# Two graph attention layers in float32 on one core: the second chunk's queries and keys kept whole, a respaced slot table, five stack copies a head, and own slot tables for the opening

## The chip, the cores and the metric

The kernel runs on one core of one Trainium2 chip. The metric is the device time in microseconds (us) of that core, the median of the runs. The engines' names in the profile: PE is the matrix engine and PEld its weight loads, DVE the vector engine, ACT the scalar engine, POOL the general engine, SP the one that issues copies (its queue is SPq).

## The reference

For each of 16 graphs of 512 tokens and 256 features, two attention layers, each with a layer norm and a ReLU ahead of it and the input added behind it (cut to what matters):

```python
h = maximum(layernorm(x), 0); x = x + L0(h, adj)
h = maximum(layernorm(x), 0); x = x + L1(h, adj)
# L0, 4 heads of 64
sim = q @ k.T / 8; sim = where(adj, sim, -max); out = (softmax(sim) @ v) @ Wo + bo
# L1, 8 heads of 32
m = h @ map_w.T + map_b                  # per head: n = m / max(|m|, 1e-8)
q = m @ q_w.T + q_b;  k = m @ k_w.T + k_b
p = softmax(where(mask, -1e10, q @ k.T / sqrt(32))) * keep
a = (n @ n.T > 0.1) * p
out = relu((a @ gcn(h)) @ gcn_W.T / (a.sum() + 1))
```

## The kernel before

Work is cut into **units**: one head and one tile of 128 query rows, 128 x 512 weights. An X unit belongs to layer 0 (4 heads x 4 tiles = 16 a graph), a Y unit to layer 1 (32 a graph). The program is a list of **bodies**, k = -2 to 17, each of 48 **slots**; every engine walks the same list in its own program, and only semaphores tie them together. Eight times in a body the six slots hold units by the pattern Y Y X X Y Y. Body k holds the X units of graph k + 1 and the Y units of graph k - 1, so bodies 1 to 14 hold both kinds, bodies -1 and 0 X alone, bodies 15 and 16 Y alone; a slot whose unit does not exist is empty. "Slot 20" below is the place in a body, from 0.

A unit passes through the engines with fixed lags in slots. PE makes its scores (an X pair together), DVE masks them and takes the row's extreme (`mask_and_max`), ACT takes the exponential (`exp`), two slots later DVE selects by cosine for a Y unit (`select`; PE's `cosines` stand there too) or takes the reciprocal for an X unit, which POOL multiplies in (the L856 line). Five slots after its scores PE turns the weights (`turn_weights`), ACT copies them out, and six slots after a group of six has ended PE multiplies by the values (`times_values`, the task `pv`). Scores and cosines use four PSUM banks in rotation (`take_ring`): PE waits until the user four places back is done with its bank.

All other products are **fills** (table `FILLS`: task, graph relative to k, part, slot), PE work in two more PSUM banks used in turn, emptied by ACT or DVE: transposes of normed tokens (`h0_turn`, `h1_turn`, `n_turn`), projections (`q0`, `k0`, `v0`, `mv`, `q1`, `k1`), `out_proj`, `finish`. Float32 products run on pairs of a high and a low part. ACT copies a result to one of two `stage` buffers, and POOL makes the two parts (`take_parts`: a cast, L809, then a subtraction, L811); ACT can't fill a stage buffer until the parts of the one two before are taken. The rest stands in `STEPS_AT`: layer norm steps, masks, norms, `add_bo` (POOL adds a bias row to the kept input; DVE's emptying of `out_proj` waits for it).

The part halves of layer 1's `q1`, `k1` and `n_turn` go to one buffer `parts`, first for chunk 0 (heads 0 to 3), then for chunk 1. SP's `stack(g, c)` (L307 to L316) copies them into `stationary` and `moving`, four rows of each for four heads, 32 copies of 128 KB a chunk. `take_parts` for chunk 1 waits until all copies of chunk 0 have landed, since it overwrites their source. The walk of slots, `take_work`, `take_parts` and `stack` are the functions to follow. In the opening (bodies -2 to 0) the same table holds, with the three weight folds put in by `FOLD_AT`.

Of the kernel before, what the change touches and what calls it, by code (L numbers as in the profile page):

```python
# [61 lines left out]
SPLITS_AT = ((0, 42), (1, 42), (2, 43))  # L62
FOLD_AT = (("fold", FOLD_GCN, 24), ("fold_bias", FOLD_GCN_B, 26), ("fold", FOLD_Q, 28), ("fold", FOLD_K, 32),
           ("fold_bias", FOLD_QK_B, 36))
SPLIT_MAP_AT = 22


EMPTIES = {"v0": "act", "pv": "act", "out_proj": "dve", "mv": "dve", "finish": "dve", "fold_bias": "dve"}
SPLIT_TASKS = ("h0_turn", "q0", "k0", "h1_turn", "q1", "k1", "n_turn", "fold")
# [12 lines left out]
class Plan:  # L82


    def __init__(self, graphs):
# [821 lines left out]
```

## Time and profile before

| what | us |
|---|---|
| median of three runs | 1713.71 (1713.33 to 1718.16) |
| profiled execution, its own time | 1714.05 |
| its span | 1712.3 |
| PE busy / ACT / DVE / POOL | 1522.6 / 1179.9 / 1062.7 / 991.7 |
| share of PE busy | 89% |

The span runs from the first to the last instruction of the profiled execution; 1.75 us of its time lie around the span. An engine's busy time leaves out its waits.

### The profile page before, as it was taken

What the parts mean: (1) busy time and instruction counts of PE and PEld (TensorE: products, weight loads), DVE (VectorE), ACT (ScalarE), POOL (GpSimd) and SP (SyncE); (2) the same over time, 40 slices, a digit from 0 to 9 for tenths busy, and PEclk for the clock granted to TensorE, in tenths of its full rate; (3) what the DMA queues carried; (4) which work ended last, traced back from release to release, by engine and by line L of the source; (5) the groups of instructions that cost most, each with busy time, mean ns of one, the idle gap of its engine ahead of it and who ended that gap; (6) DMA issues with size and microseconds to landing.
All of it is one profiled execution on the core that took longest, in us unless ns stands there. A gap on an engine that the chain in (4) does not pass through costs nothing.

```text
span 1712.3 us, 40136 instructions
## 1 busy us (share of the span) xinstructions
PE 1522.6 (89%) x13612; PEld 1190.0 (69%) x13612; DVE 1062.7 (62%) x3383; ACT 1179.9 (69%) x2776; POOL 991.7 (58%) x1278
## 2 busy tenths in 40 slices
PE   3776999899899989989898999989899998988777
PEld 3554767677676767767686777767677776866655
DVE  1321575666666666676667666676766667666667
ACT  2442777776777777677777777777777767777566
POOL 5676566575656657565665756566575656653410
PEclk9897999999999999999999999999999999999989
DMA  4003232223233222323322232332223232222231
GB/s 123 2 25 120 102 112 112 80 98 109 100 136 112 107 82 98 112 100 136 112 112 84 99 103 100 137 112 112 87 94 105 100 136 112 112 72 110 93 132 53
DMA packets 95096, 173.04 MB, mean 101 GB/s; under 512 B 18608, under 2 KB 62128, under 8 KB 94896
## 3 DMA queue, kind: packets, MB, share of 16 engines
q1 hardware_dynamic: 94896, 170.49, 27.4%
q8 instruction: 112, 1.84, 0.5%
q14 instruction: 88, 0.72, 0.1%
HBM read 27.81 MB, written 8.39 MB: 21 GB/s over the span
## 4 chain that ended last, share of the span: by engine, by line
PE 50%; POOL 12%; issue 11%; SPq 10%; ACT 10%; DVE 5%; DMA 1%; POOLq 0%; DVEq 0%; ACTq 0%
PE work L399 14%; SPq L315 10%; PE turn L379 10%; PE work L457 5%; PE work L451 5%; ACT prob L697 4%; PE score L413 4%; PE score L425 4%; PE score L420 4%; PE work L535 3%; ACT prob_t L706 3%; POOL parts L811 3%; POOL parts L809 2%; PE work L379 2%; DVE prob L590 2%
## 5 line engine op out<-in xcount | busy, mean ns | idle before, releaser
L578 DVE CUSTOM_DVE_ANT_0 prob<-score,mask_sb 128x512 f32<-128x512 f32 x768 | 524.0, 685 | 409.1 <-PE score L420 274.5
L697 ACT ACTIVATE prob<-prob,row_min 128x512 f32<-128x512 f32 x768 | 559.2, 728 | 128.9 <-DVE row_min L578 128.5
L706 ACT COPY prob_t<-turn 128x512 f32<-128x512 f32 x768 | 447.6, 584 | 267.8 <-PE turn L379 265.5
L379 PE MATMUL turn<-ident,prob 128*128 128x128 f32 x3072 | 473.5, 277 | 42.2 <-POOL prob L856 31.5
L379 PEld LDWEIGHTS turn<-ident,prob 128*128 128x128 f32 x3072 | 377.9, 142 | 148.3 <-POOL prob L856 47.9
L590 DVE SCALAR_TENSOR_TENSOR prob<-score,prob 128x512 f32<-128x512 f32 x512 | 349.2, 685 | 14.7 <-PE score L425 13.9
L856 POOL TENSOR_SCALAR prob<-prob,inv 128x512 f32<-128x512 f32 x256 | 176.7, 695 | 183.5 <-DVE inv L586 175.9
L420 PE MATMUL score<-moving,stationary 128*128 128x512 f32 x512 | 242.0, 473 | 11.0 <-DVE row_min L578 11.0
L425 PE MATMUL score<-moving,stationary 128*128 128x512 f32 x512 | 220.4, 435 | 6.3 <-DVE row_min L578 3.1
L451 PE MATMUL work<-prob_t,v_sb 128*64 128x128 f32 x2048 | 141.4, 280 | 44.1 <-ACT prob_t L706 38.9
L413 PE MATMUL score<-k_parts,q_parts 64*128 64x512 f32 x1024 | 155.7, 422 | 20.1 <-DVE prob L590 18.4
L451 PEld LDWEIGHTS work<-prob_t,v_sb 128*64 128x64 f32 x2048 | 112.6, 138 | 70.2 <-issue 52.2
L697 ACT ACTIVATION_READ_ACCUMULATOR prob<-prob,row_min 128x1 f32 x768 | 148.9, 194 | 0.0
L457 PE MATMUL work<-prob_t,tok_v 128*32 128x128 f32 x4096 | 139.2, 277 | 10.0 <-ACT prob_t L706 9.8
L425 PEld LDWEIGHTS score<-moving,stationary 128*128 128x128 f32 x512 | 98.0, 192 | 55.7 <-issue 36.3
L413 PEld LDWEIGHTS score<-k_parts,q_parts 64*128 64x128 f32 x1024 | 89.5, 188 | 67.6 <-issue 49.9
L809 POOL CAST parts<-stage 128x512 fp32r<-128x512 f32 x96 | 58.8, 612 | 131.2 <-DMA moving<-parts 67.9
L811 POOL TENSOR_TENSOR parts<-stage,parts 128x512 fp32r<-128x512 f32 x96 | 123.2, 1283 | 7.9
L420 PEld LDWEIGHTS score<-moving,stationary 128*128 128x128 f32 x512 | 97.9, 191 | 42.8 <-issue 25.3
L457 PEld LDWEIGHTS work<-prob_t,tok_v 128*32 128x32 f32 x4096 | 104.9, 110 | 32.2 <-issue 22.9
L765 POOL TENSOR_SCALAR minus_mean<-mean_var 128x2 f32<-128x2 f32 x64 | 12.3, 193 | 198.3 <-DVE mean_var L608 198.0
L399 PE MATMUL work<-h_high,q_w 128*128 128x512 f32 x256 | 97.5, 422 | 6.6 <-POOL h_low L811 6.6
(94 smaller groups left out, 2221.5 us busy)
## 6 DMA issues: line engine op xcount, KB each, us to landing
stationary<-parts SPq DMA_DIRECT2D x512, 128.0 KB, 2.1
moving<-parts SPq DMA_DIRECT2D x512, 128.0 KB, 2.1
tok<-x_dram SPq DMA_DIRECT2D x16, 512.0 KB, 3.7
adj_raw<-adj_dram SPq DMA_DIRECT2D x32, 256.0 KB, 4.6
x_kept<-x_dram SPq DMA_DIRECT2D x16, 512.0 KB, 4.0
out_dram<-x_kept SPq DMA_DIRECT2D x16, 512.0 KB, 4.5
tok_v<-wq_dram SPq DMA_DIRECT2D x1, 256.0 KB, 4.2
tok_v<-wk_dram SPq DMA_DIRECT2D x1, 256.0 KB, 4.4
```

Source lines behind the costliest of these rows:

```text
L379: return nc.tensor.transpose(dst, src, ident[:, :])
L399: made = nc.tensor.matmul(dst, stat[a], mov[b], start=first and n == 0, stop=last and n == 2)
L413: made = nc.tensor.matmul(dst[:, :], q0_parts[rows, u.chunk, a, q], k0_parts[rows, u.chunk, b, :], start=n == 0, stop=n == 3)
L420: nc.tensor.matmul(banks[0][:, :], stationary[:, u.chunk, u.j, 0, q], moving[:, u.chunk, u.j, 1, :], start=True, stop=True).then_inc(score ...
L425: nc.tensor.matmul(dst[:, :], stationary[:, u.chunk, u.j, 1, u.tile * P:(u.tile + 1) * P], moving[:, u.chunk, u.j, 0, :], start=True, stop ...
L451: last = nc.tensor.matmul(dst[D0 * u.j:D0 * u.j + D0, 0:P], v0[:, c, u.head * D0:(u.head + 1) * D0], prob_t[:, u.n % TURN_RING, c, :], sta ...
L457: last = nc.tensor.matmul(dst[D1 * u.j:D1 * u.j + D1, P:2 * P], v1[u.graph % 2][:, c, u.head * D1:(u.head + 1) * D1], prob_t[:, u.n % TURN ...
L578: nc.vector.tensor_tensor_reduce(out=prob[:, r, :], in0=score_bank[plan.score_ring[u.n] % SCORE_BANKS][:, :], in1=(mask0, mask1)[layer][:, ...
L590: nc.vector.scalar_tensor_tensor(out=prob[:, r, :], in0=score_bank[plan.cos_ring[u.nth] % SCORE_BANKS][:, :], scalar=COS_MIN, in1=prob[:, ...
L697: nc.scalar.activation(prob[:, r, :], prob[:, r, :], ACT.Exp, bias=row_min[:, r:r + 1], scale=-1.0, accum_out=total).then_inc(exped, 1)
L706: nc.scalar.copy(prob_t[:, u.n % TURN_RING].rearrange("p c q -> p (c q)"), turn_bank[u.n % 2][:, :]).then_inc(turn_copied, 1)
L856: nc.gpsimd.tensor_scalar(prob[:, r, :], prob[:, r, :], inv0[:, col:col + 1], 1.0, ALU.mult, ALU.mult).then_inc(normed, 1)
```

## The change

1. The chunk 1 halves of `q1` and `k1` no longer pass through `stage`. ACT copies them whole, `q1` to a buffer of its own and `k1` to half of `tok1`, and POOL splits them at new steps `q1_parts`, `k1_parts` at slots 38 and 39; their fills stand at slots 27 and 30 instead of 37 and 38.
2. `FILLS` and `STEPS_AT` are respaced: `q0`, `k0` of chunk 0 from 45 and 46 to 37 and 39, of chunk 1 from 1 and 3 (next body) to 46 and 1, `h0_turn` from 40 and 42 to 33 and 34, layer 0's norm steps from 30 and 32 to 25 and 28, `add_bo` from 33 to 41.
3. `stationary` and `moving` become one tensor `stacks`, and `stack` issues five copies a head instead of eight: three of 256 KB, two of 128 KB, the same bytes.
4. Bodies -2, -1 and 0 get 12, 16 and 34 slots and tables of their own (`HEAD_SLOTS`, `HEAD_FILLS`, `HEAD_STEPS`), in which every slot of the first 16 holds an X unit; the folds are split by DVE.
5. Some small buffers share space (`sum0`, `norm2`, `qk_b_cols` are updated in place).

```diff
+HEAD_SLOTS = {-2: 12, -1: 2 * STEPS, 0: 34}
...
-    ("q1", 0, 0, 19), ("k1", 0, 0, 20), ("n_turn", 0, 0, 25), ("finish", -1, 0, 30),
-    ("q1", 0, 1, 37), ("k1", 0, 1, 38), ("n_turn", 0, 1, 39), ("h0_turn", 2, 0, 40), ("h0_turn", 2, 1, 42),
-    ("out_proj", 1, 0, 43), ("q0", 2, 0, 45), ("k0", 2, 0, 46),
+    ("q1", 0, 0, 20), ("k1", 0, 0, 22), ("n_turn", 0, 0, 25), ("q1", 0, 1, 27), ("k1", 0, 1, 30), ("finish", -1, 0, 31),
+    ("h0_turn", 2, 0, 33), ("h0_turn", 2, 1, 34), ("q0", 2, 0, 37), ("k0", 2, 0, 39), ("n_turn", 0, 1, 40),
+    ("out_proj", 1, 0, 43), ("q0", 2, 1, 46),
...
+                if k in HEAD_SLOTS:
+                    step, j = divmod(s, 2)
+                    kind = "X" if step < STEPS else None
...
-    STACK_DMAS = 2 * 4
+    STACK_DMAS = 5
...
-                wait_parted(sp, "n_turn", g, c)
+                for task in ("q1", "k1", "n_turn"):
+                    wait_parted(sp, task, g, c)
...
-                    for dst, first, rows in ((stationary, 0, (0, 0, 1, 1)), (moving, 1, (0, 1, 0, 1))):
-                        for r, which in enumerate(rows):
-                            sp.dma_start(dst[r:P:4, c, j, :, :].bitcast(F32),
-                                         parts[j:P:HC1, which, first:first + 2, :]).then_inc(stacked[c][j], DMA)
+                    for r, (stat, mov) in enumerate(((0, 0), (0, 1), (1, 1))):
...
+                        src = bass.AP(src.tensor, src.offset, [[row, D1], [(mov - stat) * kind + tokens, 2], [1, 2 * tokens]])
+                        sp.dma_start(stacks[r:P:4, c, j, :, :].bitcast(F32).rearrange("p (s w) n -> p s (w n)", s=2),
+                                     src).then_inc(stacked[c][j], DMA)
+                    sp.dma_start(stacks[3:P:4, c, j, 0:2, :].bitcast(F32), parts[j:P:HC1, 1, 0:2, :]).then_inc(stacked[c][j], DMA)
+                    sp.dma_start(stacks[3:P:4, c, j, 2:4, :].bitcast(F32), parts[j:P:HC1, 0, 1:3, :]).then_inc(stacked[c][j], DMA)
...
+                    if kept_whole(task, part):
+
+                        if task == "q1" and g >= 1:
+                            wait_parted(act, "q1", g - 1, part)
+                        elif task == "k1":
+                            act.wait_ge(bank_filled, plan.bank_no["n_turn", g, 0] + 1)
+                        dst = whole_of(task)
```

What the tables move, first on POOL, from `add_bo` to the second X weights behind it. Before, slots 33 to 40 (the three `parts` pairs are q1, k1 and n_turn of chunk 1):

```order
L822 TENSOR_TENSOR x_kept2<-x_kept2,bo_row 128x1024
L856 TENSOR_SCALAR prob<-prob,inv0 128x512
L785 TENSOR_SCALAR mask0_sb<-adj_raw0 128x512
L856 TENSOR_SCALAR prob<-prob,inv0 128x512
L790 TENSOR_SCALAR mask1_sb<-adj_raw1 128x512
L809 CAST parts<-stage 128x512
L811 TENSOR_TENSOR parts<-stage,parts 128x512
L809 CAST parts<-stage 128x512
L811 TENSOR_TENSOR parts<-stage,parts 128x512
L809 CAST parts<-stage 128x512
L811 TENSOR_TENSOR parts<-stage,parts 128x512
L856 TENSOR_SCALAR prob<-prob,inv0 128x512
```

Now, slots 37 to 41, the same engine (q1_whole and tok_v hold the whole copies):

```order
L886 TENSOR_TENSOR q0_parts<-stage,q0_parts 128x512
L884 CAST parts<-q1_whole 128x512
L886 TENSOR_TENSOR parts<-q1_whole,parts 128x512
L884 CAST k0_parts<-stage 128x512
L886 TENSOR_TENSOR k0_parts<-stage,k0_parts 128x512
L884 CAST parts<-tok_v 128x512
L886 TENSOR_TENSOR parts<-tok_v,parts 128x512
L933 TENSOR_SCALAR prob<-prob,sum0 128x512
L884 CAST parts<-stage 128x512
L886 TENSOR_TENSOR parts<-stage,parts 128x512
L933 TENSOR_SCALAR prob<-prob,sum0 128x512
L899 TENSOR_TENSOR x_kept2<-x_kept2,bo_row 128x1024
```

`add_bo` (x_kept2) stood ahead of the split pairs and now stands behind five of them and two X weights, two slots ahead of `out_proj`.

PE in the stretch with the fewest fills, slots 33 to 36. Before it holds no fill at all between the `pv` lines (L451, L457) and the next slot:

```order
L425 MATMUL score2<-moving,stationary 128x512
L379 MATMUL turn1<-ident,prob 128x128 x4
L425 MATMUL score3<-moving,stationary 128x512
L379 MATMUL turn0<-ident,prob 128x128 x4
L420 MATMUL score0<-moving,stationary 128x512
L379 MATMUL turn1<-ident,prob 128x128 x4
L420 MATMUL score1<-moving,stationary 128x512
L379 MATMUL turn0<-ident,prob 128x128 x4
L451 MATMUL work1<-prob_t,v0_sb 64x128 x8
L457 MATMUL work1<-prob_t,tok_v 32x128 x16
```

Now, the same slots from 33 on:

```order
L437 MATMUL turn0<-ident,prob 128x128 x4
L437 MATMUL work1<-ident,tok0 128x128 x4
L478 MATMUL score0<-stacks 128x512
L437 MATMUL turn1<-ident,prob 128x128 x4
L437 MATMUL work0<-ident,tok0 128x128 x4
L478 MATMUL score1<-stacks 128x512
L437 MATMUL turn0<-ident,prob 128x128 x4
L509 MATMUL work1<-prob_t,v0_sb 64x128 x8
L515 MATMUL work1<-prob_t,tok_v 32x128 x16
```

The two turns of layer 0's tokens (tok0) have come in ahead of the `pv`; `q1` and `k1` of chunk 1 came in six and three slots ahead of this piece.

ACT in the opening, from the first X weights on (L697 and L760 are the exponentials, L706 and L769 the copies of turned weights). Before, two units' exponentials and two copies alternate:

```order
L697 ACTIVATE prob,sum0<-prob,row_min 128x512 x2
L734 COPY stage<-work1 128x512
L721 COPY v0_sb<-work0 128x512
L706 COPY prob_t<-turn0 128x512
L706 COPY prob_t<-turn1 128x512
L697 ACTIVATE prob,sum0<-prob,row_min 128x512
L721 COPY v0_sb<-work1 128x512
L697 ACTIVATE prob,sum0<-prob,row_min 128x512
L719 COPY o_t<-work0 128x128
```

Now, from the same place:

```order
L760 ACTIVATE prob,sum0<-prob,row_min 128x512 x4
L784 COPY v0_sb<-work0 128x512
L760 ACTIVATE prob,sum0<-prob,row_min 128x512
L784 COPY v0_sb<-work1 128x512
L769 COPY prob_t<-turn0 128x512
L760 ACTIVATE prob,sum0<-prob,row_min 128x512
L815 ACTIVATE mv_w<-parts 128x2x256
L769 COPY prob_t<-turn1 128x512
L760 ACTIVATE prob,sum0<-prob,row_min 128x512
L769 COPY prob_t<-turn0 128x512
```

Five exponentials come before the first turned weights, where it was two.

## Rows read from the trace of the kernel before

**Rows 1.** Stretches: length, busy time of each engine (instructions), PE clock, DMA share, GB/s

```profile
0.00:100.00 100.00, 61.84 (x425) 47.48 (x426) 24.40 (x82) 37.99 (x84) 60.36 (x90) 0.95 0.20 59
100.00:200.00 100.00, 75.03 (x515) 56.34 (x514) 34.96 (x114) 45.47 (x106) 66.42 (x88) 0.88 0.28 101
...
600.00:700.00 100.00, 92.81 (x851) 73.00 (x850) 66.06 (x212) 73.26 (x173) 61.58 (x80) 1.00 0.29 107
...
632.00:654.00 22.00, 18.04 (x181) 13.31 (x180) 15.92 (x55) 16.03 (x39) 12.72 (x20) 1.00 0.46 176
```

**Rows 2.** SP's issues in time: start, duration, copy, count

```profile
136.39 2.42 SPq L315 DMA_DIRECT2D stationary<-parts  x4
...
219.71 0.37 SPq L323 DMA_DIRECT2D tok<-x_dram  x1
...
632.84 2.70 SPq L315 DMA_DIRECT2D stationary<-parts  x4
...
652.10 2.50 SPq L315 DMA_DIRECT2D moving<-parts  x4
...
1416.74 0.37 SPq L323 DMA_DIRECT2D tok<-x_dram  x1
```

**Rows 3.** PE in body 5, in time: start, duration, group, idle before and releaser

```profile
604.78 0.70 PE L399 MATMUL work<-mv_w,h_high 128*128 128x512 f32 x2 [1.07 <-POOL h_low L811]
...
640.40 1.20 PE L413 MATMUL score<-k_parts,q_parts 64*128 64x512 f32 x8 [1.31 <-DVE prob L590]
...
659.49 1.09 PE L451 MATMUL work<-prob_t,v_sb 128*64 128x128 f32 x16 [0.88 <-ACT prob_t L706]
```

**Rows 4.** Who waited for whom, whole span: sum, times, longest

```profile
POOL parts L809 <- DMA moving<-parts: 67.9, 15, 12.2
```

**Rows 5.** PE in body 15, behind the last k1, in time

```profile
1631.05 0.39 PE L399 MATMUL work<-h_high,k_w 128*128 128x512 f32 x1
1642.95 1.93 PE L457 MATMUL work<-prob_t,tok_v 128*32 128x128 f32 x32 [9.06 <-ACT prob_t L706]
```

**Rows 6.** POOL at the very start, in time

```profile
9.68 0.62 POOL L785 TENSOR_SCALAR mask_sb<-adj_raw 128x512 bf16<-128x512 uint8 x1 [8.02 <-DMA adj_raw<-adj_dram]
...
21.43 1.58 POOL L811 TENSOR_TENSOR h_low<-stage,h_high 128x512 fp32r<-128x512 f32 x1
```

**Rows 7.** PE in the opening, in time

```profile
30.71 1.20 PE L413 MATMUL score<-k_parts,q_parts 64*128 64x512 f32 x8 [1.68 <-POOL k_parts L811]
...
43.58 1.20 PE L413 MATMUL score<-k_parts,q_parts 64*128 64x512 f32 x8
...
98.94 1.89 PE L535 MATMUL work<-wo_sb,o_t 128*128 128x256 f32 x8
...
175.33 0.73 PE L420 MATMUL score<-moving,stationary 128*128 128x512 f32 x2
```

**Rows 8.** The chain that ended last, pieces of body 5: start, duration, work

```profile
664.04 1.73 PE work L535 x8
665.76 1.14 PE score L413 x8
...
670.50 1.39 PE work L399 x6
```

**Rows 9.** POOL in body 5, slots 33 to 39, in time

```profile
647.07 2.39 POOL L822 TENSOR_TENSOR x_kept<-x_kept,bo_row 128x1024 f32<-128x1024 f32 x1
...
656.20 0.61 POOL L809 CAST parts<-stage 128x512 fp32r<-128x512 f32 x1 [3.87 <-DMA moving<-parts]
...
658.13 0.61 POOL L809 CAST parts<-stage 128x512 fp32r<-128x512 f32 x1
```

**Rows 10.** DVE at out_proj, slot 43 of body 5, in time

```profile
665.80 0.69 DVE L636 TENSOR_TENSOR x_kept<-work,x_kept 128x512 f32<-128x512 f32 x1 [1.70 <-PE work L535]
666.41 0.68 DVE L590 SCALAR_TENSOR_TENSOR prob<-score,prob 128x512 f32<-128x512 f32 x1
```

**Rows 11.** PE's cosines at slot 45 of body 5

```profile
667.52 0.48 PE L425 MATMUL score<-moving,stationary 128*128 128x512 f32 x1
```

More of the change, by code:

```diff
@@ L60, with kept_whole @@
 SPLITS = 4
[L62 to L69, printed above, removed]
+HEAD_FILLS = {
+    -2: (("h0_turn", 0, 0, 4), ("h0_turn", 0, 1, 5), ("q0", 0, 0, 7), ("k0", 0, 0, 8), ("q0", 0, 1, 9), ("k0", 0, 1, 10)),
+    -1: (("v0", 0, 0, 3), ("v0", 0, 1, 4), ("fold", 0, FOLD_GCN, 6), ("fold_bias", 0, FOLD_GCN_B, 7),
+         ("fold", 0, FOLD_Q, 8), ("fold", 0, FOLD_K, 9), ("h0_turn", 1, 0, 11), ("h0_turn", 1, 1, 12), ("q0", 1, 0, 14),
+         ("k0", 1, 0, 15)),
+    0: (("q0", 1, 1, 1), ("out_proj", 0, 0, 2), ("k0", 1, 1, 4), ("out_proj", 0, 1, 6), ("v0", 1, 0, 6), ("v0", 1, 1, 7),
+        ("fold_bias", 0, FOLD_QK_B, 8), ("h1_turn", 0, 0, 10), ("h1_turn", 0, 1, 10),
[3 rows of a table added]
+    1: (("n_turn", 0, 1, 4),),
+}
+HEAD_STEPS = {
[7 rows of a table added]
+        ("m_square", 0, 0, 12), ("m_square", 0, 1, 13), ("m_sums", 0, 0, 14), ("m_norms", 0, 0, 14), ("n_scale", 0, 0, 15),
+        ("m_square", 0, 2, 14), ("m_square", 0, 3, 15), ("m_sums", 0, 1, 16), ("m_norms", 0, 1, 16), ("n_scale", 0, 1, 17),
[3 rows of a table added]
+}
+EMPTIES = {"v0": "act", "pv": "act", "out_proj": "dve", "mv": "dve", "finish": "dve", "fold": "dve", "fold_bias": "dve"}
+SPLIT_TASKS = ("h0_turn", "q0", "k0", "h1_turn", "q1", "k1", "n_turn")
+SPLIT_LATER = {"q1_parts": "q1", "k1_parts": "k1"}
 STAGES = 2
+def kept_whole(task, part):
+    return task in SPLIT_LATER.values() and part == 1
 class Unit:
@@ new lines, in __init__ @@
+            for task, g, part, s in HEAD_FILLS.get(k, ()):
+                self.fills[self.slot(k, s)].append((task, g, part))
+            for task, g, part, s in HEAD_STEPS.get(k, ()):
+                self.steps[self.slot(k, s)].append((task, g, part))
+            if k not in HEAD_SLOTS:
+                for task, ahead, part, s in FILLS:
+                    if 0 <= k + ahead < graphs:
+                        self.fills[self.slot(k, s)].append((task, k + ahead, part))
+                for task, ahead, part, s in STEPS_AT:
+                    if 0 <= k + ahead < graphs:
+                        self.steps[self.slot(k, s)].append((task, k + ahead, part))
@@ L126, in __init__ @@
+            for step in range(STEPS):
+                if (k, step) in ended:
+                    self.fills[ended[k, step] + LAG_PV].append(("pv", k, step))
         self.by_bank = [t for here in self.fills for t in here]
         self.bank_no = {t: n for n, t in enumerate(self.by_bank)}
-        self.staged = [t for t in self.by_bank if t[0] in SPLIT_TASKS]
+        self.staged = [t for t in self.by_bank if t[0] in SPLIT_TASKS and not kept_whole(t[0], t[2])]
         self.stage_no = {t: n for n, t in enumerate(self.staged)}
+        self.parted_no = {}
@@ L130, in __init__ @@
+        for a in range(total):
+            for key in self.fills[a]:
+                if key in self.stage_no:
+                    self.parted_no[key] = len(self.parted_no)
+            for task, g, part in self.steps[a]:
+                if task in SPLIT_LATER:
+                    self.parted_no[SPLIT_LATER[task], g, part] = len(self.parted_no)
         self.out, emptied = {}, {"act": 0, "dve": 0}
@@ L150, in slot @@
     def slot(self, k, s):
-        return k * N_SLOTS + s - self.base
+        return self.first[k] + s
     def lagged(self, a, lag):
@@ L161, in walk @@
         for k in self.bodies:
-            for s in range(N_SLOTS):
+            for s in range(HEAD_SLOTS.get(k, N_SLOTS)):
                 yield k, s, self.slot(k, s)
@@ L805, in take_parts @@
                 high, low = parts_of(task, part)
-                whole = stage[:, n % STAGES, :]
-                if task == "fold":
-                    whole = whole.rearrange("p (t d) -> p t d", t=2)
+                if kept_whole(task, part):
+                    whole = whole_of(task)
+                    if task == "k1":
+                        high, low = (w.rearrange("p (t d) -> p t d", t=QT) for w in (high, low))
+                else:
+                    whole = stage[:, plan.stage_no[key] % STAGES, :]
                 nc.gpsimd.tensor_copy(high, whole).then_inc(halved, 1)
```

116 lines of the change are left out of this document (60 added, 56 removed), and 21 rows, old and new, of tables (FILLS, HEAD_FILLS, HEAD_STEPS, STEPS_AT).

## The prediction

> **What bounds the kernel now.** I read the busy shares by stretch first. In body 5 (the stretch 600 to 700) PE is busy 92.8 of 100 us at full clock, ACT 73, DVE 66, POOL 62; in the first two hundreds PE is busy 62 and 75 [rows 1]. So PE is the bound of the middle, and three things can be won: PE's waits there, the opening, the end. The period of a body comes from SP's token loads, one a body: (1416.74 - 219.71) / 12 = 99.75 us [rows 2]. Bodies 1 to 14 take 14 of them, from the first Y scores at 175.3 to about 1570, and of each some 7 us are PE's waits.
>
> Then I read PE in order of time through body 5 for where these are. At slot 14 `mv` waits 1.07 for the low part of h. The rest lies in slots 24 to 41, where the fills are thin: 1.31 behind DVE (`finish` and a layer norm's statistics stand in one slot there), 0.88 and smaller ones at `pv`, which comes one slot after the turn whose copy it needs, with nothing between [rows 3]. Waits under 1.1 us that I don't show make up the rest of the 7. The list of waits has one more: POOL waits 67.9 us in 15 places for stack copies to land, since it may not overwrite `parts` [rows 4]. In body 15 that wait goes through `stage` and the two banks to PE: after `k1` of chunk 1 it stands still for over 9 us [rows 5]. The opening is a chain: POOL starts with a mask whose input lands at 9.5 while the norm's statistics are long there, PE gets h_low at 23.0 [rows 6]; then score pairs follow one another at 5 to 6 us, because PE turns a pair's weights before it scores the next; `out_proj` of graph 0 ends its second half's wait at 98.9, the first stack copy goes out at 136.4 and the first Y scores come at 175.3 [rows 2, 7].
>
> **The opening, bodies -2 to 0.** No work is removed; what changes is what stands ahead of what. (a) The norm now comes before the mask. Statistics end near 6.6, POOL's two norms took 10.4 to 15.4 and can now run from 5.8 to 10.8, and a mask of 0.9 between the halves' parts goes behind: h_low at about 16.6 instead of 23.0, 6.4 earlier. The four projections now all stand ahead of the first scores, but these wait only for the second one's parts on POOL, so the first scores come at 30.7 - 6.4 = 24.3 [rows 6, 7]. (b) In body -1 each slot holds a unit, so turns lag by five units instead of by two and PE no longer waits for a round trip a pair. Its work there, by the durations of before: 8 pairs at 1.14, 16 turns at 0.44, 8 `pv` at 1.03, folds 5.5, `v0` 2.9, four projections of 1.39 or turns of tokens of 0.44 in all 3.7 = about 36.5; POOL has 28, ACT 28. With 2 us for the first turn, which waits for POOL behind the last parts and masks, body -1 ends near 63 [rows 7, 8]. (c) In body 0 PE has some 18 us up to the second `out_proj`, which then ends near 81, 18 to 20 earlier than before. From there to the first stack copy it was 136.4 - 98.9 = 37.5, mostly POOL and DVE chains; I take 40, since `v0`, a fold and the X pairs now stand in it: 121. Five copies of 0.64 and 2 to land give the first head at 126, while PE still has about 8 us of projections and token turns: the first Y scores at about 128 [rows 2, 7]. POOL then waits at body 1's `q1_parts` for the copies' landing at 136, which I price at 3 us of PE. Sum: 175.3 - 128 - 3 = **44 us saved**. Bounds: 34, if the waits of (c) stay as they were, and 55, if PE runs through.
>
> **The middle, 14 bodies.** PE's work is the same, 93.0 a body (99.75 x 0.93 by the stretch [rows 1]); only its waits move. Filled: `q1` and `k1` of chunk 1 (1.39 each [rows 8]) and the token turns go into slots 27 to 34, `k1` of chunk 0 right ahead of slot 23's `pv`, and the statistics stand apart from `finish`. I keep the 1.07 of slot 14, whose slots don't change, and leave 1.5 of the other 6.
>
> The copies: 32 took from 632.8 to 654.6, 0.636 each, and I take the same issue time for a copy of 256 KB, which no row shows: 20 take 12.7, landing at 14.8 after the start. POOL comes to `q1_parts` at slot 38 about 20 us after the copies start (PE's slots 25 to 37 from its rows, less POOL's two parts of n_turn), so the wait of 3.87 is gone, with 5 us to spare [rows 2, 9].
>
> A new wait comes in its place. POOL's order from slot 37 is q0, q1_parts, k0, k1_parts, X weights, n_turn, X weights, `add_bo`. A split costs 658.13 - 656.20 = 1.93, X weights 0.69, `add_bo` 2.39 [rows 9]. Count from the start of PE's slot 36. PE ends q0 at 3.6 (two slots of 1.0 and 1.39 for itself, with gaps), ACT's copy is there at 4.35, and POOL ends at 4.35 + 5 x 1.93 + 2 x 0.69 + 2.39 = 17.8. PE meanwhile goes through slots 37 to 43: q0 and k0 1.39 each, n_turn 0.44, one `pv` 2.0, the units, `out_proj` 1.73, and ends that at 15.2 [rows 8]. DVE must wait for `add_bo` before it can empty `out_proj`: 2.6 us. Behind it in DVE's program stands the `select` of slot 41, and PE's cosines of slot 45 need its score bank. Before, DVE was through with that select at 667.1 and PE came at 667.5, so only 0.4 is covered [rows 10, 11]; the X pair of 1.14 is in that time already. I take 2.0 for PE, since any small wait of PE between slots 37 and 43 shortens this one. Period: 93.0 + 1.07 + 1.5 + 2.0 = 97.6, and as the 1.5 may well be 1.2, I take 97.4. 14 x (99.75 - 97.4) = **33 us saved**. Bounds: nothing, if the 6 us only change places, and 14 x 5.2 = 73, if slot 14's wait and 0.5 are all that stay.
>
> By the Trainium skill, *DMA: Bandwidth & Descriptors*, section "Issuing engines are not separate DMA queues", the time on the sequencer to start a copy "is usually small relative to the DMA itself". Here the rows speak the other way: while SP issues without a pause the DMA engines are busy 0.46 of the time [rows 1], so the issue is the longer part, and 0.46 x 21.8 = 10 us of transfer fit into 12.7. By the rule alone the stack would take its 21.8 us still; that is a rival below.
>
> **The end, bodies 15 to 17.** The standstill of 9 to 11 us in body 15 was ACT holding a stage buffer whose parts POOL could not take [rows 4, 5]. Now ACT copies `q1` and `k1` whole and PE goes on; the first copies of stack(15, 0) still wait for n_turn, but last 8 us less. Body 16 has no such wait and stays. **10 us saved**; bounds 5 and 14.
>
> The small buffers shared in place and DVE's splitting of the folds cost nothing on the path: DVE is busy 24 and 35 of the first two hundreds [rows 1], and without that cover the three folds would cost some 5 us once.
>
> **The sum**, against the profiled execution's own time, 1714.05, which is the median of the runs (1713.71) within 0.02%: 1714 - 44 - 33 - 10 = **1627 us**, a ratio of 0.949.
>
> **The rivals.**
>
> *A. No wait at add_bo.* If POOL takes its parts sooner (ACT's copy ready earlier) or DVE is behind PE there anyway, the 2.0 fall away: 14 x 2 = 28 more, **1600**. For it: the margins are a few tenths of a microsecond a step. Against: seven operations of POOL in a row can't be shortened.
>
> *B. The copies are not faster.* If a copy of 256 KB in two pieces costs as much as two of 128 KB, the stack lasts 21.8, lands 2.5 to 3 us after POOL has come to `q1_parts`, and everything behind that, `add_bo` last, is so much later: the period is 97.4 + 2.4 = 99.8 and the middle's gain is gone. 1714 - 44 - 10 = 1660, and 5 more for the opening's own stack, **1665**. For it: no row shows such a copy. Against: loads of 512 KB took 0.37 to issue [rows 2].
>
> *C. Slower than before.* The middle would have to give back 54 us, 3.9 a body, so a period over 103.6. The mechanism with such a price is the one of B, further out: POOL's wait for the landing adds w to `add_bo`, hence w to the period, from w = 6.2 on. The stack would then have to last 20 + 6.2 = 26 us or more, 4.2 MB in 26 us, 160 GB/s; while it was issued, the core moved 176 in all [rows 1]. It needs the strided two-piece source to be moved clearly more slowly than now. At w = 7 the time is **1725**.
>
> *D. The tables change nothing.* The opening's chain stays bound by POOL and only the end's 9 us and some of the middle's come, against as much lost at `add_bo`: within 5 us of 1714. It needs both bounds of nothing at once.
>
> **How the numbers follow.** Forecast 0.45, A 0.27, B 0.21, C 0.04, D 0.03. Differences under 0.3% (5 us) can't be told from no change for this kernel, whose three runs lie 0.3% apart. Faster by more than that: 0.95; same 0.02; slower 0.03. The forecast's own range is 1612 to 1645. The range for eight in ten takes in A and most of B: 1593 to 1662.
>
> **What would show it.** PE's first Y scores near 128 (34 to 55 earlier); first X scores near 24, and POOL's first mask no longer ahead of the norm. Token loads 97.4 us apart. A new row, DVE's `x_kept` at `out_proj` waiting for POOL's `x_kept`, about 2.6 us once a body, and PE's cosines behind it; if it is missing, A. 20 copies a stack in about 12.7 us, and POOL's wait for their landing gone but for body 1; if they last over 20 us, B. No gap of 9 us in body 15. PE's busy sum about as before, near 1520. The prediction is wrong in its middle if the gaps of slots 24 to 41 turn up elsewhere, above all on POOL between slots 16 and 28, where norms, parts and layer 0's norm steps now stand close (23 us of work in 26), and X weights come late to PE's turns.

## The result, and the profile after

| what | us |
|---|---|
| kernel before, median of 4 runs | 1713.52 (1713.17 to 1718.16) |
| changed kernel, median of 4 runs | 1673.38 (1672.00 to 1673.92) |
| ratio, 95% interval | 0.9758, 0.9741 to 0.9776 |
| profiled execution of the changed kernel, its span | 1673.27, 1671.5 |
| PE busy / ACT / DVE / POOL | 1520.2 / 1174.1 / 1055.1 / 986.0 |

The change saves 40 us where I forecast 87, and 1673 lies above my range (1593 to 1662). PE's work is what it was (1520.2 busy after 1522.6), so all of the difference is in waits. I read the profile after in the order of the forecast. First the stretches, to be laid beside [rows 1] (behind the length the busy times of PE, PEld, DVE, ACT and POOL, in this order):

```profile
0.00:100.00 100.00, 74.78 (x558) 58.97 (x560) 33.89 (x121) 47.31 (x110) 63.52 (x100) 0.97 0.19 59
100.00:200.00 100.00, 79.18 (x539) 60.86 (x536) 41.02 (x123) 48.36 (x113) 68.02 (x82) 0.88 0.29 104
600.00:700.00 100.00, 93.69 (x855) 73.97 (x854) 66.16 (x214) 73.19 (x174) 62.43 (x81) 1.00 0.29 106
```

In the first hundred PE does 13 us more than before, in the second 4, in a hundred of the middle only 0.9. SP's issues, which answer to [rows 2]:

```profile
134.54 1.99 SPq L369 DMA_DIRECT2D stacks<-parts  x3
...
197.33 0.37 SPq L379 DMA_DIRECT2D tok<-x_dram  x1
209.74 1.93 SPq L369 DMA_DIRECT2D stacks<-parts  x3
...
222.13 0.59 SPq L372 DMA_DIRECT2D stacks<-parts  x1
...
1388.73 0.37 SPq L379 DMA_DIRECT2D tok<-x_dram  x1
```

Three copies of 256 KB are issued in 1.93, 0.64 each, and a stack of 20 goes from 209.74 to 222.72, 13.0 us. In that time the DMA engines' busy share has gone up, while share times length has stayed the same, 10.2 before and 10.0 now; first a stack of before, then this one:

```profile
632.84:654.60 21.76, 17.80 (x178) 13.27 (x178) 15.68 (x55) 15.42 (x37) 11.90 (x19) 1.00 0.47 183
209.74:222.72 12.98, 12.53 (x117) 9.92 (x115) 10.04 (x38) 10.45 (x25) 6.77 (x13) 1.00 0.77 302
```

The token loads split the gain. The load at 197.33 stands in body 1 (the expectation of e5 calls it that of body 0), as 219.71 does in the kernel before, and comes 22.4 us earlier; the twelve periods up to the last take (1388.73 - 197.33) / 12 = 99.28 each, after 99.75, which is 5.6 in all; behind the last load the spans leave 1671.5 - 1388.73 = 282.8 after 295.6, so 12.8. Together 40.8, the difference of the two spans.

The opening on PE, answering to [rows 7] (start, duration, group, idle before and its releaser):

```profile
25.71 0.50 PE L471 MATMUL score<-k_parts,q_parts 64*128 64x512 f32 x2
...
83.72 1.03 PE L593 MATMUL work<-wo_sb,o_t 128*128 128x256 f32 x4
...
119.46 1.89 PE L593 MATMUL work<-wo_sb,o_t 128*128 128x256 f32 x8
...
124.67 0.92 PE L437 MATMUL turn<-ident,prob 128*128 128x128 f32 x4 [2.29 <-POOL prob L933]
130.67 1.12 PE L437 MATMUL work<-ident,tok_v 128*128 128x128 f32 x4 [5.09 <-DVE x_kept L699]
...
139.58 1.07 PE L437 MATMUL work<-ident,tok 128*128 128x128 f32 x8 [2.19 <-POOL tok L846]
144.91 0.76 PE L457 MATMUL work<-h_high,q_w 128*128 128x512 f32 x1 [4.27 <-POOL h_low L886]
...
150.96 0.63 PE L478 MATMUL score<-stacks 128*128 128x512 f32 x2
```

Up to the second `out_proj` of graph 0 (83.72) the chain runs nearly as I drew it. Behind the `out_proj` of graph 1 (119.46) four waits of 13.8 us stand before the first Y scores. The longest, 5.09, is for DVE, which waits for POOL's `add_bo`. Two stretches of PE say it in sums:

```profile
83.70:121.30 37.60, 35.07 (x284) 28.15 (x282) 13.52 (x44) 20.94 (x50) 22.29 (x31) 1.00 0.06 15
121.30:151.00 29.70, 15.86 (x80) 12.10 (x80) 2.48 (x9) 5.34 (x10) 21.90 (x27) 0.71 0.36 142
```

The first holds 35.1 us of PE's work in 37.6 us; in the second PE is busy half of the time, and at a granted clock of 0.71, so that it stood at its lower level, 1.2 GHz, for much of it: a projection's product takes 0.63 there and 0.40 elsewhere.

The middle, body 5, in time, answering to [rows 9 to 11]. POOL, from slot 40 to `add_bo`:

```profile
634.41 0.70 POOL L933 TENSOR_SCALAR prob<-prob,sum 128x512 f32<-128x512 f32 x1
635.06 0.62 POOL L884 CAST parts<-stage 128x512 fp32r<-128x512 f32 x1
635.76 1.27 POOL L886 TENSOR_TENSOR parts<-stage,parts 128x512 fp32r<-128x512 f32 x1
637.01 0.69 POOL L933 TENSOR_SCALAR prob<-prob,sum 128x512 f32<-128x512 f32 x1
637.67 2.37 POOL L899 TENSOR_TENSOR x_kept<-x_kept,bo_row 128x1024 f32<-128x1024 f32 x1
```

DVE, its emptying of `out_proj` and the select behind it:

```profile
640.14 0.69 DVE L699 TENSOR_TENSOR x_kept<-work,x_kept 128x512 f32<-128x512 f32 x1 [4.41 <-POOL x_kept L899]
640.75 0.68 DVE L648 SCALAR_TENSOR_TENSOR prob<-score,prob 128x512 f32<-128x512 f32 x1
```

PE, from `out_proj` over the cosines of slot 45 to `times_values` of slot 47:

```profile
635.66 1.89 PE L593 MATMUL work<-wo_sb,o_t 128*128 128x256 f32 x8
...
641.50 0.51 PE L483 MATMUL score<-stacks 128*128 128x512 f32 x1 [1.95 <-DVE prob L648]
...
645.66 1.09 PE L509 MATMUL work<-prob_t,v_sb 128*64 128x128 f32 x16 [0.47 <-ACT prob_t L769]
```

POOL ends `add_bo` at 640.04; PE ended `out_proj` at 637.55, so DVE starts 2.6 us late, the figure of the forecast. PE's cosines then wait 1.95 for the select behind it, and the next `times_values` 0.47 for an ACT copy that is late for the same reason. Among the waits of the whole span:

```profile
DVE x_kept L699 <- POOL x_kept L899: 73.5, 15, 14.2
...
PE score L483 <- DVE prob L648: 25.7, 13, 2.3
...
POOL parts L884 <- DMA stacks<-parts: 4.5, 2, 3.6
```

The new wait is there once a body; POOL's wait for copies to land has fallen from 67.9 [rows 4] to 4.5.

### The profile page after: what moved, and what is told of

It is laid out like the page before. It is cut to its first block, busy times and chain, and to the rows that moved or that the text cites. A ratio compares the mean times of both kernels' runs of the same rounds, so it can differ in the third digit from the quotient of the medians.

```text
span 1671.5 us, 39777 instructions
## 1 busy us (share of the span) xinstructions
PE 1520.2 (91%) x13612; PEld 1192.8 (71%) x13612; DVE 1055.1 (63%) x3389; ACT 1174.1 (70%) x2773; POOL 986.0 (59%) x1272
## 4 chain that ended last, share of the span: by engine, by line
PE 57%; issue 13%; ACT 12%; POOL 11%; DVE 6%; DMA 0%; DVEq 0%; POOLq 0%; ACTq 0%
PE work L457 15%; PE turn L437 10%; PE work L509 6%; ACT prob L760 6%; PE work L515 6%; PE score L471 6%; PE score L483 5%; PE score L478 5%; ACT prob_t L769 4%; POOL x_kept L899 2%; DVE prob L648 2%; PE work L593 2%; DVE prob L636 2%; PE work L437 2%; POOL h_low L886 1%
## 5 line engine op out<-in xcount | busy, mean ns | idle before, releaser
L760 ACT ACTIVATE prob<-prob,row_min 128x512 f32<-128x512 f32 x768 | 559.7, 729 | 130.0 <-DVE row_min L636 128.1
L769 ACT COPY prob_t<-turn 128x512 f32<-128x512 f32 x768 | 447.2, 584 | 251.2 <-PE turn L437 249.8
L437 PE MATMUL turn<-ident,prob 128*128 128x128 f32 x3072 | 467.4, 275 | 19.2 <-POOL prob L933 10.3
L933 POOL TENSOR_SCALAR prob<-prob,sum 128x512 f32<-128x512 f32 x256 | 177.6, 696 | 188.9 <-DVE sum L644 181.6
L483 PE MATMUL score<-stacks 128*128 128x512 f32 x512 | 220.7, 436 | 28.0 <-DVE prob L648 25.7
L478 PE MATMUL score<-stacks 128*128 128x512 f32 x512 | 237.7, 465 | 1.7 <-DVE row_min L636 1.6
L483 PEld LDWEIGHTS score<-stacks 128*128 128x128 f32 x512 | 96.8, 190 | 83.0 <-issue 41.1
L760 ACT ACTIVATION_READ_ACCUMULATOR prob<-prob,row_min 128x1 f32 x768 | 149.0, 194 | 0.0
L478 PEld LDWEIGHTS score<-stacks 128*128 128x128 f32 x512 | 97.0, 189 | 34.9 <-issue 25.0
L457 PE MATMUL work<-h_high,q_w 128*128 128x512 f32 x256 | 99.7, 431 | 10.3 <-POOL h_low L886 5.6
L457 PE MATMUL work<-mv_w,h_high 128*128 128x512 f32 x256 | 87.6, 424 | 18.7 <-POOL h_low L886 17.5
L884 POOL CAST h_high<-stage 128x512 fp32r<-128x512 f32 x64 | 39.2, 613 | 97.0 <-ACT stage L801 97.0
```

Of the source, the lines that this page charges most:

```text
L437: return nc.tensor.transpose(dst, src, ident[:, :])
L457: made = nc.tensor.matmul(dst, stat[a], mov[b], start=first and n == 0, stop=last and n == 2)
L478: nc.tensor.matmul(banks[0][:, :], stacks[:, u.chunk, u.j, STACK_Q, q], stacks[:, u.chunk, u.j, STACK_K, :], start=True, stop=True).then_i ...
L483: nc.tensor.matmul(dst[:, :], stacks[:, u.chunk, u.j, STACK_NS, u.tile * P:(u.tile + 1) * P], stacks[:, u.chunk, u.j, STACK_NM, :], start= ...
L760: nc.scalar.activation(prob[:, r, :], prob[:, r, :], ACT.Exp, bias=row_min[:, r:r + 1], scale=-1.0, accum_out=total).then_inc(exped, 1)
L769: nc.scalar.copy(prob_t[:, u.n % TURN_RING].rearrange("p c q -> p (c q)"), turn_bank[u.n % 2][:, :]).then_inc(turn_copied, 1)
```

## The experiments

All times are medians; each ratio is to runs of the kernel before on the same chip (their medians: 1715.1 for e1 to e4, 1713.35 for e5 to e8, 1714.58 for e9 to e11, 1717.19 for e12).

**e1 to e4: what `add_bo` and the copies cost in the changed kernel.** In the first two only `add_bo` moves, in e3 both at once:

```diff
 STEPS_AT:                                         # e1, e3
-    ("add_bo", 1, 0, 41),
+    ("add_bo", 1, 0, 32),
 HEAD_STEPS[0]:                                    # e2, e3
-    ("add_bo", 1, 0, 18)
+    ("add_bo", 1, 0, 9)
```

> The changed kernel with one line of its steady table altered: add_bo of the next graph at slot 32 instead of 41, where POOL stood idle 5.4 us before the next token parts. Theory T1 (the wait of DVE for add_bo, 4.4 us a body in the trace, stalls PE 1.95 us a body, and nothing is queued up right behind it): 14 x 1.9 = 27 us less, 1646. Rival R1 (the stall only hides others, which come out when it goes: POOL's row of five splits in slots 37 to 41 is the bound): under 8 us less, 1666 to 1673, with the idle time found at other rows of the same body. The DVE wait for x_kept must be gone from the steady bodies in either case.

> The changed kernel with add_bo of graph 1 in body 0 at slot 9 instead of 18, nothing else. There DVE waits 14.2 us for it, PE 5.1 us for DVE, and layer 0's statistics of graph 2, which stand behind it on DVE, come late. Theory T2 (this one wait delays the chain to the first stack copy and the token parts of graph 2): first stack copy 5 to 8 us earlier than 134.5, first Y scores 8 to 10 us earlier than 151.0, time 8 to 10 us less, 1664. Rival R2 (the chain of norms on POOL, two of 2.9 us with parts between, binds anyway): first stack copy at most 2.3 us earlier, which is the add_bo itself leaving its place, time 2 us less, 1671.

> Both moves of add_bo together (slot 32 in the steady table, slot 9 in body 0). If the two are independent the savings add: T1 with T2 gives 1637, T1 with R2 1644, R1 with T2 1660.

e1: **1632.61**, ratio 0.9517 (0.9494 to 0.9540), 40.8 us under the changed kernel (38.3 by the spans of the profiled executions), far more than the 27 or so that a mere 1.95 a body gives. The period is (1354.70 - 196.66) / 12 = 96.5, 2.8 less. The same place of body 5 on PE in e1:

```profile
624.58 1.89 PE L593 MATMUL work<-wo_sb,o_t 128*128 128x256 f32 x8
...
628.24 0.48 PE L483 MATMUL score<-stacks 128*128 128x512 f32 x1
...
632.03 1.10 PE L509 MATMUL work<-prob_t,v_sb 128*64 128x128 f32 x16
```

From `out_proj` to that `times_values` it is 7.45 us; in the changed kernel it is 645.66 - 635.66 = 10.0. So one late `add_bo` costs PE 2.2 at the cosines and 0.35 more behind them. Both waits of the rows above are gone.

e2: **1664.49**, 0.9702 (0.9684 to 0.9720), 8.9 less. That is the number that I expected, but by luck: the first stack copy goes out at 130.71, 3.8 earlier and not 5 to 8, the first Y scores come at 148.01, 3.0 earlier and not 8 to 10, the token load of body 1 at 193.35, 4.0 earlier, and the rest is in the last bodies. There the clock differs. 20 us at the start of body 15, columns as in [rows 1], in the changed kernel:

```profile
1550.00:1570.00 20.00, 14.71 (x78) 11.57 (x79) 8.26 (x23) 6.55 (x17) 5.78 (x9) 0.66 0.25 87
```

The same place in e2:

```profile
1546.00:1566.00 20.00, 15.05 (x128) 12.02 (x129) 12.02 (x30) 9.11 (x22) 6.74 (x9) 0.91 0.21 68
```

With about equal busy time PE got through 128 instructions at a granted clock of 0.91 and through 78 at 0.66. Behind the last token load e2 needs 278.6 us, the changed kernel 282.8, at the same period. So 4 of the 8.9 came from the opening's chain; the 4 behind the last load go with a clock that fell for a shorter time.

e3: **1627.50**, 0.9487 (0.9466 to 0.9508). The two gains add only in part (1623.7 would be the full sum), because part of each is the clock's. Over 50 us in body 15 the profiled executions of e1 and e3 both have 0.86, and e2 has 0.93. The single executions show what that is worth: in e1 two ran at a mean granted clock of 0.986 and took 1635.0 us, two at 0.991 and 0.992 took 1630.1; in e3 one ran at 0.987 and took 1631.7, three at 0.990 to 0.993 took 1627.2 to 1627.7. At like clocks e3 is 3 us under e1, which is what the opening's `add_bo` gives there: the token load of body 1 comes 3.1 earlier.

e4 gives the changed kernel its eight copies back:

```diff
-    STACK_DMAS = 5
+    STACK_DMAS = 8
...
+                    for r, (stat, mov) in enumerate(((0, 0), (0, 1), (1, 1), (1, 0))):
+                        for first, which in ((0, stat), (1, mov)):
+                            sp.dma_start(stacks[r:P:4, c, j, 2 * first:2 * first + 2, :].bitcast(F32),
+                                         parts[j:P:HC1, which, first:first + 2, :]).then_inc(stacked[c][j], DMA)
```

> The changed kernel with eight stack copies of 128 KB a head again, same bytes, everything else as changed. What the five copies are worth. If the wait for their landing reaches the queue of POOL ahead of q1_parts: a stack lasts 20.4 instead of 13 us, lands at about 22 after its start, POOL gets to q1_parts some 19 to 20 us after it, so 2.5 us more a body in front of add_bo, which is already late: 14 x 2.5 = 35 us more, and 8 for the opening, 1716. If the whole copies alone already take the wait off the path: under 10 us more, 1673 to 1683.

e4: **1684.79**, 0.9817 (0.9792 to 0.9843), 11.4 slower than the changed kernel, period (1398.42 - 196.70) / 12 = 100.1, 0.86 more. That lies between my two figures, near the second. POOL's waits for landing are 32.1 us in 15 places, where the kernel before has 67.9. The longest is in body 15, POOL first and then PE in the same time:

```profile
1624.44 0.61 POOL L879 CAST parts<-q_whole 128x512 fp32r<-128x512 f32 x1 [13.55 <-DMA stacks<-parts]
...
1620.34 0.63 PE L432 MATMUL turn<-ident,prob 128*128 128x128 f32 x4 [0.26 <-ACT prob_t L764]
```

While POOL stands still for 13.55 us, PE waits no longer than 0.26 at once: with `q1` and `k1` kept whole and their fills at 27 and 30, POOL's wait no longer reaches PE, even with eight copies.

**e5 and e6: the opening's tables alone, the copies alone.** e5 sets `HEAD_SLOTS = {}` and puts the folds at slots 24 to 36 of body -1 again, with the respaced steady tables everywhere. e6 is the kernel before with the two halves of `stacks` and the five copies as its only edit.

> The changed kernel without the opening's own tables: bodies -2 to 0 have 48 slots and the respaced tables again, the folds stand at the slots of before. If the opening's tables brought what the token loads say (22.4 us up to the load of body 0, 24.4 to the first Y scores), the time is 1673 + 23 = 1696 (1692 to 1701). Rival: the respaced tables by themselves already bring about half of it, as norms and projections stand earlier in them; then 1684 or less. Rival: the opening's tables brought the 44 that I forecast and something else lost 20 of it later; then 1710 or more.

> The kernel before with one edit, five copies a head in place of eight. A stack should take 13 us to issue in place of 22. Theory 1: the copies' shorter time alone removes POOL's waits for their landing (67.9 us in 15 places to under 10) and the standstill of body 15, and little of PE's waits in the middle: 1714 - 8 (end) - 3 = 1703, and 1698 if the small wait of 0.88 at slot 35 hangs on it too. Rival: the standstill of body 15 hangs on the stage buffers and not on the copies' length; then at most 4 us come, 1710 or more. Rival: the copies are worth as much as in the changed kernel, 11.4 us, all of it in the middle.

e5: **1694.17**, 0.9885 (0.9870 to 0.9899), so the opening's own tables are worth 20.8 us, as expected; first Y scores at 175.50 again. e6: **1694.93**, 0.9894 (0.9875 to 0.9914): the five copies alone bring 18.4 us, more than any of my three expectations had. The token loads put 219.71 - 213.69 = 6.0 of it in the opening, 12 x (99.75 - 99.30) = 5.4 in the middle and 9.9 behind the last load (21.3 together, since the profiled execution is the fastest of the four, at 1692.81). The standstill of body 15 [rows 5] has shrunk from 9.06 to this (PE in e6):

```profile
1623.39 1.08 PE L462 MATMUL work<-prob_t,tok_v 128*32 128x128 f32 x32 [1.36 <-ACT prob_t L711]
```

So shorter copies alone are enough against that standstill; e4 has shown that the whole copies with their moved fills are enough too, with eight copies. e5 and e6 stand side by side: copies without the rest 1694.9, copies with the respaced tables 1694.2. **The respaced tables as they are, with the whole copies, bring no gain that these runs can tell**: the 0.8 us lie well inside the spread of e6's runs (1692.81 to 1700.25). The period in e5 is 99.38, in e6 99.30; e5 comes 4.3 later to the token load of body 1 and needs 2.8 less behind the last one. What the tables win in filled gaps, 2.8 a body by e1, their own `add_bo` takes back.

**e7: eight copies without the late `add_bo`.** The edits of e3 and e4 together.

> Both earlier add_bo (steady slot 32, opening slot 9: 1627.5 us with five copies), with eight copies of 128 KB a head. The eight copies cost 11.4 us in the changed kernel. Theory 1: they cost that by making POOL late at q1_parts and with it at add_bo in slot 41, the last of its row; with add_bo at 32 that way is gone, and they cost under 4 us: under 1632. Rival: they also make q0's and k0's parts and the X weights late, which stand behind q1_parts, so the cost stays 8 to 14: 1636 to 1641.

e7: **1640.80**, 0.9573 (0.9558 to 0.9589), 13 above e3. My theory 1 fell: the eight copies cost as much without the late `add_bo`, and the rival had 1636 to 1641. Period 96.93 after 96.49 (5.2 in twelve), 1.0 up to the token load of body 1, and 4.5 behind the last one; POOL's waits for landing are back, as in e4 (32.1); in its row of the waits, sum, times and longest:

```profile
POOL parts L879 <- DMA stacks<-parts: 32.0, 14, 13.3
```

In body 5 the rival's mechanism is there: POOL comes late to the X weights, and PE's turn of them waits 1.70 (in e3 0.22 at this place):

```profile
625.49 0.66 PE L432 MATMUL turn<-ident,prob 128*128 128x128 f32 x4 [1.70 <-POOL prob L928]
```

**e8: the norm of graph 2 ahead of n_turn's parts in body 0,** on e3.

```diff
-    ("ln0_stats", 2, 0, 22), ("ln0_apply", 2, 0, 22), ("ln0_stats", 2, 1, 23), ("ln0_apply", 2, 1, 23),
+    ("ln0_stats", 2, 0, 18), ("ln0_apply", 2, 0, 20), ("ln0_stats", 2, 1, 18), ("ln0_apply", 2, 1, 20),
```

> Both earlier add_bo (1627.5 us), and in body 0 the norm of graph 2 moved up from slots 22 and 23 to 18 (statistics, DVE) and 20 (POOL), ahead of n_turn's parts. In the run with both, POOL starts this norm at 130.6, token turns wait for it until 135.7 and q0 for h_low until 141; the first Y scores come at 147.2. Theory 1: that chain is what lies between the first stack copy and the first Y scores; with it ahead, the first Y scores come at 143 to 144 and the whole gets 3 to 4 us shorter, 1624, though the first copy goes out up to 5 us later. Rival: n_turn's parts and so the stack are what is waited for, and the whole is as much later as the first copy is: 1631.

e8: **1627.51**, 0.9499 (0.9483 to 0.9515), not to be told from e3. The places moved the way of theory 1, but by less: first copy at 133.44, 2.5 later; first Y scores at 145.14, 2.0 earlier (3 to 4 expected); the token load of body 1 at 190.50, 3.0 earlier. The span of its profiled execution is 4.1 shorter, but the medians don't show it, so the verdict is open.

**e9 to e12: can the small waits that remain be filled?** All on e8. e9 moves four fills into or towards the slots of a `times_values`, e10 one, e11 all five, e12 only one of e9's:

```diff
-    ("k0", 1, 1, 1),                                                    # e9, e11
+    ("k0", 1, 1, 5),
-    ("k1", 0, 1, 30),                                                   # e9, e11, e12
+    ("k1", 0, 1, 29),
-    ("h0_turn", 2, 0, 33), ("h0_turn", 2, 1, 34),                       # e9, e11
+    ("h0_turn", 2, 0, 34), ("h0_turn", 2, 1, 35),
-    ("h1_turn", 0, 1, 12),                                              # e10, e11
+    ("h1_turn", 0, 1, 11),
```

> The kernel of the last run (both earlier add_bo, norm of graph 2 ahead: ratio 0.9499 to the kernel before), with four steady fills put right ahead of the times_values of their slot: k0 of chunk 1 from slot 1 to 5, k1 of chunk 1 from 30 to 29, h0_turn from 33 and 34 to 34 and 35. There PE now waits 0.56, 0.31 and 0.58 for ACT's copy of the turned weights. Theory 1: each of these waits goes, since PE has work of 0.6 to 1.4 where it stood: 1.0 to 1.4 a body, 14 to 20 us in all, 1609 to 1613, period 95.3. Rival: the small waits only move on to the slots that lost their fill, as I said of the middle's waits in the prediction's lower bound: 1625 to 1630. Rival: POOL gets k0's and h0's parts too late for the X scores, slower than 1632.

> The same base kernel with h1_turn's second half at slot 11 in place of 12, so that ACT and POOL have its parts one slot sooner for mv at slot 14, where PE waits 1.08 a body for POOL's h_low. Theory 1: the wait falls to zero, 14 x 1.08 = 15 us, 1612. Rival: the norm of that half, whose statistics stand behind out_proj in slot 7, is not ready at slot 11; then PE waits there for POOL's tok in its place and nothing is won: 1625 to 1630, or slower.

> Both edits of this call together. If both waits go and don't come up elsewhere, the gains add: 1594 to 1600, a period of 94.2. If PE then meets the next engine's pace (ACT is busy 73 of 96, DVE 65), some of it comes back: 1600 to 1612.

e9: **1634.91**, 0.9536 (0.9521 to 0.9551), period 97.36. e10: **1636.90**, 0.9549 (0.9530 to 0.9568), period 97.64. e11: **1641.37**, 0.9578 (0.9561 to 0.9596), period 98.19. e8 has 96.52. All are slower than e8, against every first theory. PE in body 5 of e9, slot 35 and on:

```profile
604.10 0.60 PE L437 MATMUL work<-ident,tok 128*128 128x128 f32 x4
605.87 1.09 PE L509 MATMUL work<-prob_t,v_sb 128*64 128x128 f32 x16 [1.18 <-ACT stage L801]
...
610.61 0.47 PE L457 MATMUL work<-h_high,q_w 128*128 128x512 f32 x1 [0.63 <-POOL h_low L886]
```

ACT at the same time:

```profile
604.52 0.72 ACT L760 ACTIVATE prob<-prob,row_min 128x512 f32<-128x512 f32 x1
...
605.24 0.57 ACT L801 ACTIVATE stage<-work 128x512 f32<-128x512 f32 x1
```

The 0.58 for ACT's copy of the weights is gone, but `times_values` needs a work bank itself, and of the two one holds the first `h0_turn`, which ACT empties only at 605.24, behind an exponential. 1.18 stands where 0.58 stood, and 0.63 more where q0 now finds the parts one slot late. One of the four moves does not do what its expectation says. The `times_values` of slot 5 belongs to the body before and stands ahead of the table's fills in that slot, so `k0` comes behind it (at 641.17), and the wait that it was meant to fill is as it was:

```profile
639.13 1.09 PE L509 MATMUL work<-prob_t,v_sb 128*64 128x128 f32 x16 [0.56 <-ACT prob_t L769]
```

In e10 `mv`'s wait of 1.08 is gone and paid for with more, on PE at slot 11:

```profile
657.17 0.60 PE L437 MATMUL work<-ident,tok_v 128*128 128x128 f32 x4
659.62 1.09 PE L509 MATMUL work<-prob_t,v_sb 128*64 128x128 f32 x16 [1.85 <-ACT stage L801]
```

> The base kernel of the last call (ratio 0.9499) with one of its four moved fills alone: k1 of chunk 1 at slot 29, right ahead of that slot's times_values, in place of 30. In the run with all four moved, the wait of 0.32 at that times_values was gone, while the 1.18 and 0.63 that came in its place stood behind h0_turn, which goes through ACT's copy into a stage buffer two slots in a row. Theory: k1 there costs nothing, since the next user of its bank is two fills on; 14 x 0.3 = 4 us are won, 1623, ratio 0.9475, period 96.2. Rival: its bank is the one that times_values needs second, so the wait only changes its name: 1627 to 1632.

e12: **1623.26**, 0.9455 (0.9436 to 0.9474), the fastest, 3% under the changed kernel; period 96.14 after 96.52. `k1` at 29 stands alone, its predecessor in the banks (`q1` at 27) has been taken two slots before, and in body 5 the wait of 0.32 is gone with no other in its place. The 4.3 us under e8 are what was expected, but they are under the 0.3% that I can tell apart: the runs of the two kernels just don't overlap (1622.15 to 1626.58, 1626.87 to 1629.82).

## Why the prediction was wrong, step by step

**The opening, forecast 44, measured 22.4 to the token load of body 1 (24.4 to the first Y scores; 20.8 of the time by e5, which has the five copies on both sides).** Steps (a) and (b) were right to a few us: first X scores at 25.71 (24.3 forecast), the second `out_proj` ending its wait at 83.72 (81). Step (c) failed, twice.

First, I took 40 us from there to the first stack copy, from 37.5 of before, in which PE was idle for a quarter; it was 50.8. The two stretches, before and now:

```profile
98.94:136.39 37.45, 27.07 (x178) 19.95 (x176) 11.74 (x32) 14.35 (x33) 24.11 (x28) 0.91 0.06 15
83.72:134.54 50.82, 40.90 (x324) 32.60 (x323) 15.99 (x53) 22.64 (x54) 32.59 (x39) 0.91 0.05 11
```

PE's idle time is nearly the same, 10.4 and 9.9 us, and so is the granted clock; what has grown is PE's work, by 13.8 us. The score pairs are as many as before (32 products in each). More than before stand there the `times_values` (128 products, not 48), the turns of weights (58, not 30), twice the `v0`, twice the `out_proj` and a bias fold. Of all this my 40 held 2.5 us.

Second, I put the first Y scores 7 us behind the first copy; they came 16.4 behind, of which PE works 10.0 at a granted clock of 0.77 and waits 6.5. From slot 16 of body 0 on there are fills and no units, so each round trip of graph 2 through POOL (tokens 2.19, h_low 4.27) is bare. Together with 2.7 at the start these are the 23 us between 128 and 150.96. Of them e2 gives back 3.0: `add_bo`, which in the opening too stands behind norms and parts, at 127.48. e8 gives 2.0 for the order of the norm. The rest is read from the rows, and no run takes it away.

**The middle, forecast 33, measured 14 x 0.47 = 7.** Nearly all of these 7 can be had from the copies, which alone bring 0.45 a body (e6). The mechanism of the new wait was named and its DVE part was right to the tenth (2.6 us late at `out_proj`). Two sizes were off. The stall costs PE 2.8 a body by e1 and not 2.0: no small wait elsewhere swallowed it, as I had assumed in taking 2.0, and the `times_values` behind it pays again. And "1.5 left of the other 6" was too little. e1 has no `add_bo` wait and still stands at 96.5, where 93.0 + 1.07 + 1.2 to 1.5 gives 95.3 to 95.6: PE's small waits there (0.56, 0.33, 0.32, 0.58 before `times_values` and turns, 0.58 before an X pair, 0.25) are 2.6 beside the 1.08 of slot 14. Most are for ACT's copies of turned weights, two for DVE and POOL. e9 to e11 show that a fill set on them can bring a work bank's wait in, e12 that `k1` at 29 doesn't. (The 93.0 was itself rounded up: 99.75 x 0.928 is 92.6.) 0.8 and 1.0 a body, over 14 bodies, are 25 of the 26 us that are missing. The lower bound of my term (nothing, if the 6 us only change places) was nearer to it than the value taken.

**The copies** took 0.64 each as forecast, and rival B is out. Their worth was hidden in my sum: I booked their main effect as "the wait of 3.87 is gone, with 5 us to spare" and gave it no term of its own, yet on the kernel before e6 measures 18.4 us for them, nearly half of the whole gain; in the changed kernel they are worth 11.4 (e4) and without the late `add_bo` 13 (e7). Fewer, larger copies of the same bytes shortened the stack from 21.8 to 13.0 at the same 10 us of busy DMA engines, so issuing was what took the time. By the Trainium skill, *DMA: Bandwidth & Descriptors*, section "Issuing engines are not separate DMA queues", the time to start a copy is usually small beside the copy itself. For one copy the traces agree (about 0.6 us to issue, 2.1 to 2.5 to land); for 20 or 32 in a row they don't, since the landings overlap and the issues add up.

**The end, forecast 10, measured 12.8 less 0.9 for two periods.** The size was right; that my cause was at work beside another I hadn't seen is luck. I wrote that ACT's whole copies free PE in body 15, and e4 bears that out with eight copies: no standstill, and 287.0 us behind the last load after 295.6. But e6 keeps the stage buffers and has 9.9 us of gain there from the copies alone. Either is enough; e4 has the respaced fills too, so what the whole copies do by themselves no run shows. By the comparison with e2 the changed kernel lost some 4 us there again to the clock.

**The rivals.** A's condition (no wait at `add_bo`) doesn't hold; e1 and e3 show what it would be worth, 41 and 46 us (the second with the opening's too), not the 28 that I gave. B's condition doesn't hold either, and its price was too high: I gave the slow copies 33 us in the middle and 5 in the opening, e4 has them in the changed kernel and loses 11.4, with a period only 0.86 longer. D, the tables change nothing, I gave 0.03. For the steady tables it is what happened, beside the copies and the opening that worked.

**The sum** as the runs have it: copies 18.4 (e6), steady tables with the late `add_bo` 0.8 (e6 to e5), opening 20.8 (e5 to the changed kernel), in all 40.0. The split depends on this order: taken out last, the copies are worth 11.4 (e4).

## What to carry to other kernels

When a respaced schedule moves a step behind a row of others on a serial engine, price the wait it makes at its full length times the number of loops, plus what is late behind it: one bias add of 2.4 us, nine slots too late, took back all that the new table won in the middle (41 us come back in e1). Before booking a rearrangement of steps as the cause of a gain, ask what the smallest edit alone would do; here five copies for eight gave 18 us where the new table gave 1. And before you fill a gap in front of a consumer with work that uses the same pair of buffers, look at who empties the other buffer and when: two token turns one slot apart made the gap longer (e9), one projection with an empty neighbour closed it (e12).

## What the runs showed of the hardware beside this

In body 15 PE is busy for about the same share of 20 us in three kernels, and its granted clock was 0.66 (changed kernel), 0.91 (e2) and, before the change, this:

```profile
1580.00:1600.00 20.00, 14.21 (x137) 11.27 (x135) 13.72 (x37) 9.62 (x23) 6.58 (x11) 1.00 0.44 157
```

The granted clock fell in the changed kernel behind a wait of 2.94 us, and the four turns behind it took 1.09; e2 waited 2.93 at the same place, and the same turns took 0.63. First the changed kernel, then e2:

```profile
1552.43 1.09 PE L437 MATMUL work<-ident,tok_v 128*128 128x128 f32 x4 [2.94 <-POOL tok_v L846]
1548.09 0.63 PE L437 MATMUL work<-ident,tok_v 128*128 128x128 f32 x4 [2.93 <-POOL tok_v L846]
```

The kernel before waited 2.94 there too and stayed at full clock. So this wait alone doesn't decide whether the clock falls from 2.4 to 1.2 GHz, and what does, these runs leave open. A copy of 256 KB in two strided pieces cost no more to issue than a piece of 128 KB (0.64 us from one start to the next), landing in 2.5 us against 2.2:

```profile
stacks<-parts SPq DMA_DIRECT2D x384, 256.0 KB, 2.5
stacks<-parts SPq DMA_DIRECT2D x256, 128.0 KB, 2.2
```
